# Down product of the experts one step later, behind PV, in a pipelined transformer layer

**Profiler page.** How to read it: one execution, slowest core, us unless ns; L and a number is a source line. 1 busy time by engine, 2 the same in 40 slices (tenths; PEclk the granted TensorE clock), 3 DMA queues, 4 the chain that set the end, 5 groups by cost and what they waited for, 6 DMA issues and landing times.

```text
span 436.1 us, 18770 instructions
## 1 busy us (share of the span) xinstructions
PE 403.1 (92%) x7827; PEld 352.3 (81%) x7827; DVE 353.8 (81%) x901; ACT 293.7 (67%) x607; POOL 184.5 (42%) x320
## 2 busy tenths in 40 slices
PE   8898887999999999999999999999999999999846
PEld 3797677898989888888989898888889898888625
DVE  4888467788898897888898997978888888878775
ACT  7555647686878778686868786886868686657221
POOL 4669425171726455361717254452717161411010
PEclk9999899999999999999999999999999999999998
DMA  8411847758492929376594929284675739000000
GB/s 252 133 27 40 235 62 232 114 178 167 142 203 76 233 58 259 70 221 127 164 182 137 206 70 239 55 250 85 209 126 188 147 130 207 12 4 14 8 8 26
DMA packets 84277, 57.77 MB, mean 132 GB/s; under 512 B 7776, under 2 KB 76256, under 8 KB 84064
## 3 DMA queue, kind: packets, MB, share of 16 engines
q1 hardware_dynamic: 82848, 56.51, 51.4%
q10 hardware_dynamic: 1344, 0.06, 0.3%
HBM read 31.31 MB, written 24.77 MB: 129 GB/s over the span
## 4 chain that ended last, share of the span: by engine, by line
PE 55%; DVE 24%; ACT 10%; issue 8%; POOL 2%; DMA 1%; DVEq 0%; ACTq 0%; POOLq 0%
DVE MXR L1742 12%; PE PO L700 7%; PE MX L560 6%; PE BC L700 6%; PE MX L566 5%; PE SC L560 5%; ACT PT L1118 5%; PE BA L538 4%; PE BA L540 3%; PE BA L539 3%; PE SC L566 3%; ACT XNF L1250 2%; DVE HM L1775 2%; PE BB L538 1%; DVE ST L1806 1%
## 5 line engine op out<-in xcount | busy, mean ns | idle before, releaser
L1742 DVE TRANSPOSE_TENSOR_REDUCE MXR<-MX 128x16 f32<-128x512 f32 x256 | 176.8, 704 | 44.9 <-PE MX L566 42.2
L1118 ACT ACTIVATE PT<-SC 128x512 f32<-128x512 f32 x248 | 140.1, 597 | 36.7 <-PE SC L566 31.3
L560 PE MATMUL MX<-Z,K 128*128 128x128 f16 (+1 forms) x1056 | 102.7, 217 | 11.3 <-DVE MXR L1742 7.6
L560 PE MATMUL SC<-Z,K 128*128 128x128 f16 x992 | 95.9, 216 | 2.5 <-ACT PT L1118 1.3
L560 PEld LDWEIGHTS MX<-Z,K 128*128 128x128 f16 x1056 | 64.6, 97 | 20.7 <-DVE MXR L1742 17.0
L566 PE MATMUL MX<-R,TZ 128*128 128x64 f16 x1354 | 69.5, 192 | 0.0
L560 PEld LDWEIGHTS SC<-Z,K 128*128 128x128 f16 x992 | 62.7, 97 | 5.5 <-ACT PT L1118 5.4
L566 PE MATMUL SC<-R,TZ 128*128 128x64 f16 x1270 | 65.1, 192 | 0.0
L2090 POOL TENSOR_SCALAR OC<-OC 128x256 f16<-128x256 f32 x14 | 5.7, 404 | 124.2 <-DVE OC L1725 124.2
L566 PEld LDWEIGHTS MX<-R,TZ 128*128 128x128 f16 x1354 | 56.6, 97 | 0.0
L566 PEld LDWEIGHTS SC<-R,TZ 128*128 128x128 f16 x1270 | 53.1, 97 | 0.0
(11 more groups left out here) (288 smaller groups left out, 869.5 us busy)
## 6 DMA issues: line engine op xcount, KB each, us to landing
turned_q<-QA SPq DMA_DIRECT2D x28, 512.0 KB, 4.3
R<-turned_q SPq DMA_DIRECT2D x56, 256.0 KB, 5.6
K<-wide_k SPq DMA_DIRECT2D x14, 384.0 KB, 6.6
flat_q<-QK SPq DMA_DIRECT2D x28, 128.0 KB, 2.0
Z<-flat_q SPq DMA_DIRECT2D x56, 64.0 KB, 3.6
wide_k<-QK SPq DMA_DIRECT2D x14, 192.0 KB, 2.0
XF<-in_x SPq DMA_DIRECT2D x16, 128.0 KB, 4.2
XB<-in_x SPq DMA_DIRECT2D x16, 128.0 KB, 3.7
```

The lines of the kernel that those rows point to most:

```text
L560: last = mm(o[:, :, split:QR], keys_of, moving[:, :, split:QR], start=g == 0 and not split, stop=g == NG - 1 and not groups, skip_group_ch ...
L1118: copy(PT[:, rt, :, QR * lb:QR * lb + QR], score_bank(bt, n)[:, :].rearrange("p (h l) -> p h l", h=NH), ACT.Exp, scale=SCALE).then_inc(s_e ...
L1742: v.tensor_reduce(MXR[:, rt, :].rearrange("p (j g b) -> p g j b", j=4, b=8)[:, :, :, lb], MX[n % 2][:, :].rearrange("p (h l) -> p h l", l= ...
```

**Timings so far.**

- time, median of 3 runs: 438.04 us (436.5 to 438.79)
- the profiled execution: time, span: 438.03 us, 436.1 us
- TensorE matmul busy: 403.1 us (92%)
- VectorE busy: 353.8 us (81%)
- ScalarE busy: 293.7 us (67%)
- GpSimd busy: 184.5 us (42%)
- mean granted TensorE clock: 0.992
- chain of waits: TensorE, VectorE, ScalarE, issue: 55%, 24%, 10%, 8%

**Task.**

```
x = x + attention(layernorm(x))
   # softmax(q k^T / sqrt(8) + q pos_emb[clip(r - l, -64, 8)]^T / sqrt(8)) v, then Wo, bo
n = layernorm(x)
logits = n @ gate_w.T;  sel = argmax(logits);  rw = sigmoid(max(logits))
for e in range(8):
    xs = n * (rw * (sel == e))
    out += (xs @ w_up[e].T) * silu(xs @ w_gate[e].T) @ w_down[e].T
x = x + out
```

**Change tried.**

- The down product of a batch is done one step later, directly behind PV and ahead of the gate and up products, into MX[1] (the second bank of the maxima) instead of BB. Its copy on ScalarE and the addition on GpSimd move with it, the store too, and X2 gets a third buffer, since it is needed longer.
- TensorE does the second gate and up product ahead of the query and key projection.
- ScalarE: the result copy goes behind the values; the query and key copies go behind the gate's scaling and tanh; the end of the first norm (norm1) goes from behind exponential 9 to behind exponential 1.
- VectorE: the second rows mask goes ahead of the turns of PV's output; the hidden gate and product go ahead of maxima 0; the hidden masks go behind maxima 7 and 9.
- GpSimd: rstd1 goes first in the step, behind the rows masks; the result goes last.

```diff
-        X2 = [sb(f"X2{p}", [P, NT, D], F32) for p in range(2)]
+        X2 = [sb(f"X2{p}", [P, NT, D], F32) for p in range(3)]
...
         def down_bank(bt, t):
-            return (MX[0], BC)[t] if ends(bt) else MX[1] if bt.b == NB - 2 else BB
+            return (MX[0], BC)[t] if ends(bt) else MX[1] if bt.b < NB - 4 or bt.b == NB - 2 else BB if bt.b == NB - 3 else PO
...
 TensorE, max_chunk
+                if n == 1 and (due := bt.by(-4).count(1, 1)) is not None:
+                    pe.wait_ge(s_yc, due)
...
 TensorE, step_all
                 pv(m1, 0)
                 pv(m1, 1)
+                down_half(m3, 0)
+                down_half(m3, 1)
                 gate_up(m2, 0)
+                gate_up(m2, 1)
                 project_qk(i2)
-                gate_up(m2, 1)
                 max_chunk(i1, 0)
...
                 score_chunk(i0, 8)
-                down_half(m2, 0)
                 max_chunk(i1, 9)
-                down_half(m2, 1)
                 x2_turn(m1)
...
 ScalarE, step_all
                 values(i1)
+                result(m3)
                 hidden_masks(m2)
-                qk(i2)
                 gates_scale(m2)
                 gate_tanh(m2)
+                qk(i2)
                 exps(i0, 0)
                 exps(i0, 1)
+                norm1(i3)
                 exps(i0, 2)
...
                 turned_x2(m1)
-                result(m2)
                 exps(i0, 9)
-                norm1(i3)
                 exps(i0, 10)
...
 VectorE, step_all
                 rows_mask(m2, 0)
+                rows_mask(m2, 1)
                 out_turn(m1, 0)
                 out_turn(m1, 1)
-                rows_mask(m2, 1)
...
-                maxima(i1, 0)
                 hidden_gate(m2)
                 hidden_product(m2)
+                maxima(i1, 0)
                 maxima(i1, 1)
...
+                maxima(i1, 6)
+                maxima(i1, 7)
                 hidden_mask_first(m2)
-                maxima(i1, 6)
-                hidden_mask_second(m2)
-                maxima(i1, 7)
                 maxima(i1, 8)
                 maxima(i1, 9)
+                hidden_mask_second(m2)
...
 GpSimd, step_all
+                if (due := m2.count(2, 2)) is not None:
+                    pool.wait_ge(s_xm, due)
+                rstd1(i3)
                 attention(m1)
                 hidden(m2)
                 qk(i2)
                 rstd2(m1)
                 rows2(m1)
-                rstd1(i3)
                 rows1(i3)
-                result(m2)
                 residual(i0)
+                result(m3)
```

More of the change, by code:

```diff
@@ L307, in run @@
                 step_all(i // 2, i % 2)
-        xd, xp, xl = [Batch(0, NB - k) for k in (3, 2, 1)]
+        xc, xd, xp, xl = [Batch(0, NB - k) for k in (4, 3, 2, 1)]
         def ends(bt):
@@ L471, in step_all @@
                 load_m(cur, (2, 3))
-                late = Batch(trip, u - 3)
+                late = Batch(trip, u - 4)
                 if late.there():
@@ L516, in _ @@
             load_m(xl, (2, 3))
-            store(Batch(0, NB - 4))
+            store(Batch(0, NB - 5))
+            store(xc)
             store(xd)
@@ L682, in pv @@
                     pe.wait_ge(s_exp, bt.count(NCH, NCH))
+                    if ends(bt):
+                        pe.wait_ge(s_yc, xc.count(1, 1))
                 if half == 0:
@@ L812, in down_half @@
                     pe.wait_ge(s_hm, bt.count(2, 2))
+                    if bt.b == NB - 4:
+                        pe.wait_ge(s_ot, bt.by(2).count(2, 1))
                 last = down_tile(bt, t)
@@ L860, in logits @@
                 elif (due := bt.by(-1).count(1, 1)) is not None and not ends(bt):
-                    pe.wait_ge(s_yc, due)
+                    pe.wait_ge(s_ht, due)
                 for t in range(NT):
@@ L913, in step_all @@
             def step_all(trip, u):
-                i2, i1, i0, m1, m2 = [Batch(trip, u + k) for k in (2, 1, 0, -1, -2)]
+                i2, i1, i0, m1, m2, m3 = [Batch(trip, u + k) for k in (2, 1, 0, -1, -2, -3)]
                 score_chunk(m1, 14)
@@ L1074, in _ @@
             score_chunk(xl, 2)
+            down_half(xc, 0)
             project_out(xp)
+            down_half(xc, 1)
             for n in range(3, 10):
@@ L1260, in norm2 @@
                 for t in range(NT):
-                    copy(X2F[:, t, :], X2[bt.par][:, t, :], ACT.Identity, scale=RS2[:, t, :],
+                    copy(X2F[:, t, :], X2[bt.b % 3][:, t, :], ACT.Identity, scale=RS2[:, t, :],
                          bias=NM2[:, t, :]).then_inc(s_x2f, 1)
@@ L1330, in result @@
                     act.wait_ge(s_y[prev.par], due)
-                copy(Y[bt.par][:, :, :], BB[:, 0:NT * D].rearrange("p (t d) -> p t d", t=NT),
+                copy(Y[bt.par][:, :, :], down_bank(bt, 0)[:, 0:NT * D].rearrange("p (t d) -> p t d", t=NT),
                      ACT.Copy).then_inc(s_yc, 1)
@@ L1367, in step_all @@
             def step_all(trip, u):
-                i3, i2, i1, i0, m1, m2 = [Batch(trip, u + k) for k in (3, 2, 1, 0, -1, -2)]
+                i3, i2, i1, i0, m1, m2, m3 = [Batch(trip, u + k) for k in (3, 2, 1, 0, -1, -2, -3)]
                 exps(m1, 14)
@@ L1463, in _ @@
                 exps(xl, n)
+            result(xc)
             hidden_high(xd)
@@ L1584, in norm2 @@
                 apart(dve, bt)
-                normalise(bt, X2[bt.par], MV2, RS2, X2F, s_x2f)
+                normalise(bt, X2[bt.b % 3], MV2, RS2, X2F, s_x2f)
             def gates_scale(bt):
@@ L1646, in result_last @@
                     dve.wait_ge(s_y[xl.par], xl.by(-2).half(16, 16))
-                v.tensor_tensor(Y[xl.par][:, t, :], down_bank(xl, t)[:, D * t:D * t + D], X2[xl.par][:, t, :],
+                v.tensor_tensor(Y[xl.par][:, t, :], down_bank(xl, t)[:, D * t:D * t + D], X2[xl.b % 3][:, t, :],
                                 ALU.add).then_inc(s_yf, 1)
@@ L1793, in attended @@
                 dve.wait_ge(s_xbb, bt.count(1, 1))
-                if (due := bt.by(-2).count(1, 1)) is not None:
+                if (due := bt.by(-3).count(1, 1)) is not None:
                     dve.wait_ge(s_yf, due)
-                v.tensor_tensor(X2[bt.par][:, :, :], wo_bank(bt)[:, 0:NT * D].rearrange("p (t d) -> p t d", t=NT),
+                v.tensor_tensor(X2[bt.b % 3][:, :, :], wo_bank(bt)[:, 0:NT * D].rearrange("p (t d) -> p t d", t=NT),
                                 XBB[:, :, :], ALU.add).then_inc(s_x2, 1)
@@ L1805, in ln2_stats @@
                 for t in range(NT):
-                    v.bn_stats(ST2[:, t, :], X2[bt.par][:, t, :]).then_inc(s_ln2, 1)
+                    v.bn_stats(ST2[:, t, :], X2[bt.b % 3][:, t, :]).then_inc(s_ln2, 1)
             def ln2_aggregate(bt):
@@ L1826, in result @@
                 v.tensor_tensor(Y[bt.par][:, :, :], down_bank(bt, 0)[:, 0:NT * D].rearrange("p (t d) -> p t d", t=NT),
-                                X2[bt.par][:, :, :], ALU.add).then_inc(s_yf, 1)
+                                X2[bt.b % 3][:, :, :], ALU.add).then_inc(s_yf, 1)
             def logits_max(bt):
@@ L1998, in _ @@
             maxima(x2, 6)
+            maxima(x2, 7)
             norm2(x0)
-            maxima(x2, 7)
             maxima(x2, 8)
@@ L2155, in result @@
                 apart(pool, bt)
-                g.tensor_tensor(Y[bt.par][:, :, :], Y[bt.par][:, :, :], X2[bt.par][:, :, :],
+                g.tensor_tensor(Y[bt.par][:, :, :], Y[bt.par][:, :, :], X2[bt.b % 3][:, :, :],
                                 ALU.add).then_inc(s_yf, 1)
```

**Outcome.** Slower: a run takes 2.8% more time than it did.

The changed kernel takes 449.8 us (median of 4 runs, 447.86 to 451.37) against 437.5 us for the kernel before in the same comparison: ratio 1.0277, 95% interval 1.0219 to 1.0335. That is 12.3 us slower. The profiled execution took 447.86 us, its span is 446.1 us, and the mean granted TensorE clock is 0.992 as before, so the clock explains nothing here.

What follows compares the result with a forecast made beforehand. TensorE was taken as the bound, VectorE and ScalarE close behind. X2N about 1.2 us later, about 0.9 us returned: net plus 0.3 us in some 12 steps, about plus 3 us, 441 us (433 to 447, 8 in 10).

Steps and rivals of the forecast that it cites:

- TensorE's front stretch had no room: PV and expert products on TensorE: busy 8.04 of 8.10 us, so the moved down product lengthens it by about 1.1 us.
- the product had been filler ahead of the turn: Ahead of the second norm's turn on TensorE: the down product filled a wait for X2N; without it the turn starts no earlier.
- Why X2N comes later: ScalarE ahead of X2F: moved copies and first norm's end, 2.0 us less some 0.8 us slack, delay X2N about 1.2 us.
- the give-back behind the turn: Last chunks behind the second norm's turn: they run closer without the norm and result copy among the exponentials, returning about 0.9 us.
- the net per step: Each of some 12 steps: predicted plus 0.3 us, about plus 3 us in all.

**Why the direction was right and the size wrong.**

**The main cause.** The down product of the experts, 24 matmuls and 1.34 us, stood where TensorE would otherwise have waited for the normalised rows X2N, and was moved to where TensorE had no hole. There it delays the end of the gate and up products, from which a chain runs over VectorE, GpSimd and ScalarE back to X2N and the turn of the second norm. With the product shortened by 1.0 us in its old place the kernel took 439.0 us against 439.1 us before; shortened by as much in its new place it took 440.6 us, 0.2% above before, where the whole product takes 449.8 us, 2.8% above. Moved alone, all other orders as before, it cost 2.7%: 450.5 us.

**That TensorE's front stretch had no room** (predicted: it grows by about 1.1 us) was right: from PV to the first chunk of the maxima it grew from 7.08 to 8.28 us.

**That the product had been filler ahead of the turn** was right: the turn now waits 1.28 us per step for X2N, about as long as the product that had stood there. With that turn put two chunks later on TensorE the kernel took 442.3 us, 0.9% above before instead of 2.8%.

**Why X2N comes later** was explained wrongly: about 1.2 us had been forecast and 1.09 us were measured, and that agreement is luck. The prediction let the longer front stretch delay TensorE alone and put X2N's delay down to ScalarE's queue: the query and key copies and the end of the first norm, 2.0 us less 0.8 us of slack. With the first norm's end put back alone the kernel took 449.9 us, no change; with the query and key work put back alone it took 457.8 us, worse. With the product moved and none of the reorderings the stretch from maxima chunk 0 to the turn lasted 9.87 us, exactly as before the change. The delay is the growth of the front stretch, handed on, since the work that leads to X2N starts only when the gate and up products end: 8.28 + 9.76 us from PV to the turn against 7.08 + 9.87 us, 1.09 us more. The reorderings as a whole are worth 0.16 us per step for the better (24.87 against 25.03 us), not a loss.

**The failed step is the give-back behind the turn**, predicted at 0.9 us per step and measured at 0.26 us (7.09 to 6.83 us). The kernel before was busy 6.85 of the 7.09 us there by the profile, and the changed one 6.64 of 6.83 us: there was about a quarter of a microsecond to win there, as TensorE's own chunks fill the rest. The norm's move gave none of it: with its end put back alone the stretch was 6.83 us again. With the product and its result copy moved and nothing else, it was 6.88 us. So the net per step is 1.09 - 0.26 = 0.83 us, not 0.3. Over twelve steps, the number that the prediction counted, the changed kernel goes from 2.5 us ahead to 7.8 us behind; these 10.3 us account for all of the 10.0 us between the two spans.

**The ends of the program** were left out of the sum, and nearly cancel in the traces: the changed kernel wins 2.5 us before the twelve steps and loses 2.2 us behind them, where one more down product (1.34 us) now stands. The head start comes from the first norm's earlier end: with the norm's end put back alone the steps begin at 101.73 us, with the product moved alone at 101.89 us, against 98.94 us in the changed kernel and 101.46 us before. But the medians with the norm's end early and late hardly differ (449.8 and 449.9 us), so it isn't shown that every execution has this head start. What else the ends are made of was not tried.

The Trainium skill, PSUM — Partial Sum Buffer, section "Engine vs sequencer instructions", says that the queues of ScalarE, VectorE and GpSimd are strict FIFO and that matmuls start and complete in program order. The traces agree: with the query and key work put back alone, one chunk of maxima stands 1.11 us for a bank, because the gate's product, which waits 2.58 us for the tanh, is ahead of the reduction in VectorE's program, and all that stands behind that chunk on TensorE comes later too.

**What to carry to other kernels.**

Work on the busiest engine is free where it stands just ahead of an operand that another chain delivers, and costs most of its length ahead of the work that starts such a chain (here 1.09 of 1.34 us at the turn, 0.83 us in the step). Before moving it, cut the step at two or three starts on that engine and ask of each stretch whether its length is the engine's work or a chain from outside; here the second stretch ended "with no wait, yet just in time" (its operand was ready 0.06 us before its use), so it could not get shorter, and whatever the first stretch grew by would reach the turn. Ask then where that outside chain itself begins. A give-back should be bounded by the idle time that the stretch has (here 0.24 us, and 0.26 us came back), however many items leave the queues of the other engines.

**What the runs showed of the hardware.**

The same small instruction has two lengths, and the longer one goes with what its neighbour does. VectorE's LIX, a small step of the choice of the expert, in the kernel before, then in the changed one (min/median/max in ns):

```profile
L1852 DVE SCALAR_TENSOR_TENSOR LIX<-LLT,SMALL x16: 132/568/576, 74.3 to 420.2; 128x16 f32<-128x16 f32 x16
```

```profile
L1862 DVE SCALAR_TENSOR_TENSOR LIX<-LLT,SMALL x16: 132/133/174, 72.0 to 430.2; 128x16 f32<-128x16 f32 x16
```

In the kernel before it starts at 219.29 us and ends at 219.86 us, inside and just past GpSimd's addition XBB at 219.10 to 219.83 us; in the changed kernel GpSimd is idle by then. It goes the other way as well, GpSimd's second-norm power, before and after:

```profile
L2119 POOL TENSOR_TENSOR RS<-VE,HALF x16: 707/994/1005, 66.7 to 415.8; 128x2 f32<-128x2 f32 x16
```

```profile
L2129 POOL TENSOR_TENSOR RS<-VE,HALF x16: 708/713/719, 65.2 to 425.3; 128x2 f32<-128x2 f32 x16
```

Before, VectorE's hidden mask (two operands in SBUF) ran beside it; the change moved that mask away. With the product moved alone and the masks back in their old places the median is 994 ns again. The Trainium skill, SBUF — State Buffer, section "Who interferes with whom", says that a VectorE instruction with two SBUF inputs contends with a GpSimd instruction that reads SBUF, that the ports they share are an exclusive lock, and that issue order decides which of them blocks; these rows agree, 0.44 us and 0.28 us in this case. Not every such gain reaches the time: with the first norm's end put back alone LIX lasts 558 ns again, beside another addition of GpSimd, and the step is 24.87 us as in the changed kernel.
